# A token mix in two scaled parts: the left neighbour's share moved from GpSimd to ScalarE

## The chip, the cores and the metric

One Trainium2 chip, eight cores, each with five engines: PE (TensorE, matmuls), DVE (VectorE), ACT (ScalarE), POOL (GpSimd) and SP (SyncE, which issues the DMAs). The kernel is one launch on all eight cores; each core works on two of the 16 sequences and exchanges nothing with the others. The metric is the device time in microseconds of the slowest core, lower is better.

## What is computed

A post-norm transformer layer in fp32: `x` is (16, 1024, 512). Linear attention comes first: q, k, v by one 512 x 1536 product, RMS norm, rotary turn, ReLU features, an output product, RMS norm, residual, layer norm. Its output `x` goes through a feed-forward part whose inputs are mixed with the token before:

```python
x_prev = jnp.concatenate([zeros((B, 1, C)), x[:, :-1, :]], axis=1)
xr = mu_r * x + (1.0 - mu_r) * x_prev
xk = mu_k * x + (1.0 - mu_k) * x_prev
r = sigmoid(xr @ W_r.T)
k = square(relu(xk @ W_k.T))
out = layernorm(x + r * (k @ W_v.T))
```

`mu_r` and `mu_k` hold one number per channel.

## The kernel before, in words

A core has 2048 tokens, worked in 16 tiles of 128. The program is a list of slots, written out by hand for each engine; an engine runs its own list strictly in order and waits on semaphores that the others raise. Slots 0 to 15 make q, k and v of tile `s`; from slot 9 on the attention output of tile `n = s - 9` is made too, and its norm and residual (tile `m = s - 10`, the "tail") one slot later. From slot 16 (`MIX_START`) the feed-forward part runs in 8 blocks `b` of 256 tokens, two slots each; the attention output of tiles 7 to 15 still runs between its products, up to slot 24.

All products are made of three matmuls, with each operand split into a high part (ACT copies it, rounded) and a low part (DVE or POOL subtracts). The finished tokens `y` are turned by DVE and a round trip through DRAM, and come back as `yT`: channels on partitions, four chunks `c` of 128 channels, 257 columns, of which column 0 is the token before the block (`token_before`, POOL). The DMAs are all issued by SP.

The mix of block `b + 1` is made in the second slot of block `b` (that of block 0 in slot 16). Its steps before the change:

- POOL, `difference`: token minus left neighbour, two chunks at a time (128x512), into `diff`; two instructions per block, behind `o_rms` and `token_before` and ahead of `residual` in POOL's list (L1219).
- DVE, `mixed`: eight scalar_tensor_tensor per block of 128x256, `diff * mu + left neighbour`, four for the key product (`mix_k`, i = 0 to 3) and four for the receptance product (`mix_r`, i = 4 to 7) (L983).
- ACT, `mixed_high`: four copies of 128x512 per block (L707). The two of the key mix are in the same slot, those of the receptance mix at the head of the next slot.
- DVE, `mixed_low` for the key mix (L991), POOL, `mixed_low` for the receptance mix (L1235): two subtractions each.
- PE, `key_product` (into psum_q) waits for DVE's low parts, `receptance_product` (into psum_k) for POOL's.

Other steps that are named below: `o_norm` (DVE L955) scales the attention output of the tail tile and waits for POOL's `o_rms`; `residual` (POOL L1186) adds x to it; `o_bias` (ACT L605) writes the bias into psum_o, and PE's `o_product` adds onto it, so it waits for `o_bias`; `q_denominator` (DVE L924, L928, L931, L936) and `q_scale` (L943) prepare the next tile's q; `h_stats` and `z_stats` (L960, L962) take the row statistics; `inverse_std` and `mean_shift` (POOL L1191 to L1199) turn them into scale and shift; `sums_diag` (DVE L907) writes four diagonal tiles that PE's `sums_broadcast` (L445) reads; `receptance_low` (POOL L1228) and `mix_w_low` (DVE L861) make low parts of the weights, `z_residual` (POOL L1224) adds y to the gated output; `gate_of` (ACT L723) is the sigmoid, `z_write` and `y_write` (ACT L727) write normalised rows, `key_act` (ACT L713 to L718) squares the key product and `key_low` (DVE L996) makes its low part.

Of the kernel before, what the change touches and what calls it, by code (L numbers as in the profile page):

```python
# [25 lines left out]
ALU = mybir.AluOpType  # L26
ACT = mybir.ActivationFunctionType
# [4 lines left out]
P = 128  # L32
# [19 lines left out]
def postnorm_layer(nc, x, x_T, w_kqv, b_kqv, g_kq, w_out, b_out, g_out, w_ffn, mu_rk,  # L52
# [31 lines left out]
    def sb(name, shape, dt=F32):  # L84
        return ctx.enter_context(nc.sbuf_tensor(name, shape, dt))

    def sem(name):
        return ctx.enter_context(nc.semaphore(name))
# [21 lines left out]
    with ctx:  # L110
# [35 lines left out]

        cut = cutter(area, area_r)
        yT = cut([P, 2, KC, BLK + 1])
        diff = cut([P, KC, BLK])
        mix_k, mix_r = cut([P, KC, BLK]), cut([P, KC, BLK])  # L150
        relu_u = cut([P, PAIRS, 2, BLK])
        act_u = cut([P, PAIRS, 2, BLK])
# [20 lines left out]
        y = sb("y", [P, Y_RING, D])  # L173
        y_blocks = sb("y_blocks", [P, GROUPS, KC * SQ_SIDE])
        mu = sb("mu", [P, 2, KC])
        half = sb("half", [P, 2])


# [61 lines left out]
        p_ve, p_is, p_sh, a_yw = sem("p_ve"), sem("p_is"), sem("p_sh"), sem("a_yw")  # L240

        d_yb, y_out, y_back = sem("d_yb"), sem("y_out"), [sem("y_back0"), sem("y_back1")]
        p_c, p_d = sem("p_c"), sem("p_d")
        d_m, a_m, d_ml, p_ml = sem("d_m"), sem("a_m"), sem("d_ml"), sem("p_ml")
        t_u, a_u, a_uh, a_us, d_ul = (sem(n) for n in ("t_u", "a_u", "a_uh", "a_us", "d_ul"))
        t_r, a_g, t_w, d_z, p_z, d_zr = (sem(n) for n in ("t_r", "a_g", "t_w", "d_z", "p_z", "d_zr"))
# [337 lines left out]
        def _(act):  # L584
# [84 lines left out]
            def take_kv(seq):  # L669

                act.wait_ge(t_kv, TB * (seq + 1))
                act.wait_ge(consts_set, 1)
                need(act, t_kvT, seq)
                for g in range(HC):
                    rows = slice(g * DH, (g + 1) * DH)
                    nc.scalar.activation(kv_diag[rows, :, rows], kv_cols[rows, :, 0:DH], ACT.Copy)
                nc.scalar.activation(kv_sums[:, seq, :], kv_cols[:, :, DH], ACT.Copy).then_inc(a_kd, 1)
# [15 lines left out]
            def q_high(n):  # L693
                act.wait_ge(t_qT, n + 1)
                need(act, t_o, n - 1)
                nc.scalar.activation(qT_hi[:, n % 2], chunks(psum_t), ACT.Copy).then_inc(a_qT, 1)

            def mixed_high(b, i):

                act.wait_ge(d_m, 2 * KC * b + 2 * i + 2)  # L700
                if i < PAIRS:
                    need(act, t_u, PAIRS * b)
                else:
                    need(act, t_r, BT * b)
                hi, mix = ((xk_hi, mix_k), (xr_hi, mix_r))[i // PAIRS]
                c = 2 * (i % PAIRS)
                nc.scalar.activation(hi[:, c:c + 2], mix[:, c:c + 2], ACT.Copy).then_inc(a_m, 1)  # L707
# [90 lines left out]
            for s in range(MIX_START, SLOTS - 1):  # L798
                n, m = attn_tile(s), tail_tile(s)
                b, second = mix_slot(s)  # L800
                if s == MIX_START:
                    o_squares(m)
                    q_high(n)
                    o_bias(n)
                    take_kv(1)
                    take_transposes(1)
                    mixed_high(0, 0)
                    take_sums(1)
                    mixed_high(0, 1)
                    o_squares(n)  # L810
                    for c in range(KC):
                        fold_high(1, c)
                    mixed_high(0, 2)
                    mixed_high(0, 3)
                    for c in range(KC):
                        mix_w_high(val_hi, val_stage, val_in, a_val, c)
                    y_write(m)
                    key_act(0, 0)
                    key_act(0, 1)
                    gate_of(0)  # L820
                elif not second:
                    if n is not None:
                        q_high(n)
                        o_bias(n)
                    mixed_high(b, 2)
                    mixed_high(b, 3)
                    z_write(BT * b - 2)
                    key_act(b, 0)
                    key_act(b, 1)
                    if m is not None:  # L830
                        y_write(m)
                    if n is not None:
                        o_squares(n)
                    z_write(BT * b - 1)
                    gate_of(BT * b)
                else:
                    if n is not None:
                        q_high(n)
                        o_bias(n)
                    if b + 1 < BLOCKS:  # L840
                        mixed_high(b + 1, 0)
                        mixed_high(b + 1, 1)
                    if m is not None:
                        y_write(m)
                    if n is not None:
                        o_squares(n)
                    gate_of(BT * b + 1)
                    if b == BLOCKS - 1:
                        z_write(BT * b)

        @block.vector
        def _(dve):
# [123 lines left out]
            def mixed(b, i):  # L976

                c = i % KC
                dve.wait_ge(p_d, PAIRS * b + c // 2 + 1)
                need(dve, a_m, 2 * PAIRS * (b - 1) + i // 2 + 1)  # L980
                if i >= KC:
                    need(dve, p_ml, PAIRS * (b - 1) + c // 2 + 1)
                nc.vector.scalar_tensor_tensor(  # L983
                    out=(mix_k, mix_r)[i // KC][:, c], in0=diff[:, c], scalar=mu[:, 1 - i // KC, c:c + 1],
                    in1=yT[:, b % 2, c, 0:BLK], op0=ALU.mult, op1=ALU.add).then_inc(d_m, 1)

            def mixed_low(b, i):

# [157 lines left out]
        def _(pool):  # L1146
# [64 lines left out]
                else:  # L1211
                    nc.gpsimd.tensor_copy(yT[:, b % 2, :, 0:1], yT[:, 1 - b % 2, :, BLK:BLK + 1]).then_inc(p_c, 1)

            def difference(b, i):
                c = slice(2 * i, 2 * i + 2)
                pool.wait_ge(y_back[b % 2], Y_BACK * (b // 2 + 1))
                pool.wait_ge(p_c, b + 1)
                need(pool, d_m, 2 * KC * b)
                nc.gpsimd.tensor_tensor(diff[:, c], yT[:, b % 2, c, 1:BLK + 1], yT[:, b % 2, c, 0:BLK],  # L1219
                                        ALU.subtract).then_inc(p_d, 1)  # L1220

            def z_residual(t):
                pool.wait_ge(d_z, t + 1)
                nc.gpsimd.tensor_tensor(z[:, t % 2, :], z[:, t % 2, :], y[:, t % Y_RING, :], ALU.add).then_inc(p_z, 1)  # L1224
# [17 lines left out]
            pool.memset(kv_diag[:, :, :], 0.0).then_inc(consts_set, 1)  # L1242
            for s in range(MIX_START):
                m = tail_tile(s)
                if s >= 1:
                    q_rotate(s - 1)
                if m is not None:
                    o_rms(m)
                    residual(m)
                if m is not None:  # L1250
                    inverse_std(0, m, d_mv, p_ve, p_is)
                    mean_shift(0, m, p_is, p_sh)
                k_rotate(s)
                qk_rms(s)
            for s in range(MIX_START, SLOTS):
                m = tail_tile(s)
                b, second = mix_slot(s)
                if s == MIX_START:
                    receptance_low(0)
                    q_rotate(TILES - 1)  # L1260
                    o_rms(m)
                    token_before(0)
                    difference(0, 0)
                    difference(0, 1)
                    residual(m)
                    for c in range(1, KC):
                        receptance_low(c)
                    inverse_std(0, m, d_mv, p_ve, p_is)
                    mean_shift(0, m, p_is, p_sh)
                    for i in range(PAIRS):  # L1270
                        mixed_low(0, i)
                elif b == BLOCKS:
                    inverse_std(1, LAST, d_zm, p_zv, p_zi)
                elif not second:
                    mixed_low(b, 0)
                    if m is not None:
                        residual(m)
                    mixed_low(b, 1)
                    z_residual(BT * b - 1)
                    if m is not None:  # L1280
                        inverse_std(0, m, d_mv, p_ve, p_is)
                        mean_shift(0, m, p_is, p_sh)
                    inverse_std(1, BT * b - 1, d_zm, p_zv, p_zi)
                    mean_shift(1, BT * b - 1, p_zi, p_zh)
                else:
                    if m is not None:
                        o_rms(m)
                    if b + 1 < BLOCKS:
                        token_before(b + 1)
                        difference(b + 1, 0)  # L1290
                        difference(b + 1, 1)
                    if m is not None:
                        residual(m)
                        inverse_std(0, m, d_mv, p_ve, p_is)
                        mean_shift(0, m, p_is, p_sh)
                    z_residual(BT * b)
                    if tail_tile(s + 1) is not None:
                        o_rms(tail_tile(s + 1))
                    inverse_std(1, BT * b, d_zm, p_zv, p_zi)
                    mean_shift(1, BT * b, p_zi, p_zh)  # L1300
# [55 lines left out]
```

## Time and profile before

| | |
|---|---|
| time, median of 3 runs | 381.05 us (379.68 to 381.15) |
| the profiled execution | 380.62 us, span of its slowest core 378.8 us |
| spans of the eight cores | 375.5 to 378.8 us |
| mean granted clock of TensorE on that core | 0.981 |
| busy: PE, DVE, ACT, POOL | 350.5, 275.3, 203.8, 210.1 us |

The span goes from the first to the last instruction of a core; 1.8 us of the execution lie outside it. Busy times are of the slowest core, core 0, on which all rows were read. PE's busy time is a sum of pipelined matmuls. The attention slots end at about 183 us; the slots with the mix begin there.

### The profile page before, as it was taken

Reading aid. Unit: us, or ns where it says so; the run is one execution under the profiler, and the core shown is the slowest. Engines: PE = TensorE matmul, PEld = TensorE weight load, DVE = VectorE, ACT = ScalarE, POOL = GpSimd, SP = SyncE. Lnnn points to the kernel's source line nnn. Section 1 sums busy time; section 2 is a strip of 40 time slices with the busy share of each in tenths; the row PEclk is TensorE's granted clock in tenths of the full one; section 3 lists DMA queues with packets and bytes.
Section 4 is the critical chain, followed back from the end, with each engine's and each line's share of the span. In section 5 each row is a group of like instructions: output and inputs, shape, how many; then the busy total and the mean of one; then the engine's idle time right before and its main releaser. Section 6 shows DMA issues by size and latency. Waiting matters only on the chain. (4 is left out here: it accounts for less than half of the span.)

```text
span 378.8 us, 6403 instructions; the slowest of 8 cores (375.5 to 378.8 us)
## 1 busy us (share of the span) xinstructions
PE 350.5 (93%) x2159; PEld 285.5 (75%) x2159; DVE 275.3 (73%) x458; ACT 203.8 (54%) x399; POOL 210.1 (55%) x308
## 2 busy tenths in 40 slices
PE   5988999999999999999799999899899897999993
PEld 3866788887688888888557897786777786988973
DVE  2485666645779788987499987987897849684834
ACT  4755665456666566654667174183363473545351
POOL 1035555443336557655937287487477587647353
PEclk9998999999999999999899999999999999999997
DMA  7986111111101231145350052242331424232011
GB/s 203 323 250 169 29 29 29 30 28 55 57 1 57 58 83 29 50 144 114 116 110 0 26 112 69 68 104 73 67 99 57 84 86 93 74 85 57 30 55 55
DMA packets 54945, 30.83 MB, mean 81 GB/s; under 512 B 35584, under 2 KB 44416, under 8 KB 54912
## 3 DMA queue, kind: packets, MB, share of 16 engines
q1 hardware_dynamic: 54912, 30.42, 30.3%
q8 instruction: 17, 0.28, 0.3%
q14 instruction: 16, 0.13, 0.1%
HBM read 22.02 MB, written 8.39 MB: 80 GB/s over the span
## 5 line engine op out<-in xcount | busy, mean ns | idle before, releaser
L1151 POOL TENSOR_TENSOR area<-area 128x256 f32<-128x256 f32 x32 | 23.0, 740 | 57.0 <-DVE area L886 56.9
L1191 POOL TENSOR_SCALAR var_eps<-mean_var 128x1 f32<-128x1 f32 x32 | 10.0, 312 | 64.1 <-DVE mean_var L962 61.7
L388 PE MATMUL psum_q<-wa_hi,key_hi 128*128 128x256 f32 x128 | 37.6, 294 | 6.6 <-DVE wa_lo L991 6.6
L707 ACT ACTIVATE wa_hi<-area 128x512 fp32r<-128x512 f32 x32 | 19.6, 627 | 37.3 <-DVE area L983 37.3
L390 PE MATMUL psum_q<-wa_lo,key_hi 128*128 128x256 f32 x128 | 36.9, 289 | 0.0
L388 PE MATMUL psum_v<-wa_hi,area_r 128*128 128x512 f32 (+1 forms) x92 | 36.9, 401 | 0.0
L391 PE MATMUL psum_q<-wa_hi,key_lo 128*128 128x256 f32 x128 | 36.9, 288 | 0.0
L983 DVE SCALAR_TENSOR_TENSOR area<-area,mu 128x256 f32<-128x256 f32 x64 | 33.3, 576 | 3.7 <-POOL area L1219 3.7
L390 PE MATMUL psum_v<-wa_lo,area_r 128*128 128x512 f32 (+1 forms) x92 | 35.5, 386 | 0.0
L391 PE MATMUL psum_v<-wa_hi,area_r 128*128 128x512 f32 (+1 forms) x92 | 35.4, 385 | 0.0
L388 PE MATMUL psum_k<-wa_hi,area_r 128*128 128x512 f32 x64 | 27.5, 429 | 5.8 <-DVE wa_lo L856 3.2
L727 ACT ACTIVATE y<-h_sum,shift,inv_std 128x512 f32<-128x512 f32 x16 | 13.1, 818 | 36.3 <-POOL shift L1199 36.3
L388 PEld LDWEIGHTS psum_q<-wa_hi,key_hi 128*128 128x128 f32 x128 | 25.2, 197 | 8.0 <-issue 7.9
L1151 POOL TENSOR_TENSOR q_ring<-area 128x256 f32<-128x256 f32 x32 | 24.5, 786 | 9.5 <-DVE area L886 9.5
L388 PE MATMUL psum_o<-fold_hi,qT_hi 128*128 128x512 f32 x64 | 25.7, 402 | 2.8 <-ACT psum_o L605 2.8
L1186 POOL TENSOR_TENSOR h_sum<-h_sum,x_res 128x512 f32<-128x512 f32 x16 | 23.6, 1473 | 8.3 <-DVE h_sum L955 8.3
L1224 POOL TENSOR_TENSOR area<-area,y 128x512 f32<-128x512 f32 x15 | 22.8, 1518 | 9.3 <-DVE area L1003 9.3
L388 PE MATMUL psum_k<-wa_hi 128*128 128x512 f32 x64 | 25.5, 398 | 1.5 <-POOL wa_lo L1235 1.5
L955 DVE SCALAR_TENSOR_TENSOR h_sum<-psum_o,rms,gain_o 128x512 f32<-128x512 f32 x16 | 12.0, 751 | 20.3 <-POOL rms L1180 20.3
L391 PE MATMUL psum_k<-wa_hi,area_r 128*128 128x512 f32 x64 | 26.5, 414 | 0.0
L390 PE MATMUL psum_k<-wa_lo,area_r 128*128 128x512 f32 x64 | 26.4, 412 | 0.0
L996 DVE TENSOR_TENSOR area_r<-area,area_r 128x512 fp32r<-128x512 f32 x16 | 17.3, 1080 | 11.8 <-ACT area L718 11.8
(170 smaller groups left out, 1080.7 us busy)
## 6 DMA issues: line engine op xcount, KB each, us to landing
area<-x_T SPq DMA_DIRECT2D x16, 256.0 KB, 2.9
x_res<-x SPq DMA_DIRECT2D x16, 256.0 KB, 2.7
y_mid<-y_blocks SPq DMA_DIRECT2D x64, 64.0 KB
area<-y_mid SPq DMA_DIRECT2D x64, 64.0 KB, 2.6
out<-area SPq DMA_DIRECT2D x15, 256.0 KB, 2.0
y<-w_kqv SPq DMA_DIRECT2D x8, 256.0 KB, 6.3
y<-w_ffn SPq DMA_DIRECT2D x6, 256.0 KB, 9.9
q_ring<-w_kqv SPq DMA_DIRECT2D x4, 256.0 KB, 8.7
```

The costliest lines, as they stand in the source:

```text
L388: nc.tensor.matmul(psum, lhs_hi(c), rhs_hi(c), start=(c == 0 and not onto), stop=False, skip_group_check=onto)
L390: nc.tensor.matmul(psum, lhs_hi(c), rhs_lo(c), start=False, stop=False, skip_group_check=onto)
L391: last = nc.tensor.matmul(psum, lhs_lo(c), rhs_hi(c), start=False, stop=(c == KC - 1), skip_group_check=onto)
L707: nc.scalar.activation(hi[:, c:c + 2], mix[:, c:c + 2], ACT.Copy).then_inc(a_m, 1)
L727: nc.scalar.activation(dst, src, ACT.Identity, bias=shift[:, place, n:n + 1], scale=inv_std[:, place, n:n + 1]).then_inc(done, 1)
L955: nc.vector.scalar_tensor_tensor(out=h_sum[:, n % 2, :], in0=psum_o[:, :], scalar=rms[:, n, SO:SO + 1], in1=gain_o[:, :], op0=ALU.mult, op ...
L983: nc.vector.scalar_tensor_tensor(out=(mix_k, mix_r)[i // KC][:, c], in0=diff[:, c], scalar=mu[:, 1 - i // KC, c:c + 1], in1=yT[:, b % 2, c ...
L996: nc.vector.tensor_tensor(uT_lo[:, 2 * i:2 * i + 2], act_u[:, i], f32(uT_hi[:, 2 * i:2 * i + 2]), ALU.subtract).then_inc(d_ul, 1)
L1151: last = nc.gpsimd.tensor_tensor(parts[0][:, :, side], parts[1][:, :, side], parts[2][:, :, 1 - side], ALU.add)
L1186: nc.gpsimd.tensor_tensor(h_sum[:, n % 2, :], h_sum[:, n % 2, :], x_res[:, n % 2, :], ALU.add) \
L1191: nc.gpsimd.tensor_scalar(var_eps[:, place, n:n + 1], mean_var[:, place, n, 1:2], LN_EPS, None, ALU.add).then_inc(eps_added, 1)
L1224: nc.gpsimd.tensor_tensor(z[:, t % 2, :], z[:, t % 2, :], y[:, t % Y_RING, :], ALU.add).then_inc(p_z, 1)
```

## The change

POOL's `difference` is gone. ACT writes the left neighbour times `1 - mu` into the mix tile (`before_part`: eight activations of 128x256 per block, with a scale that is one number per partition), and DVE's `mixed` adds the token times `mu` to it in place. `1 - mu` is made once, by one small POOL instruction in slot 8. In ACT's list the four parts of the key mix stand ahead of `o_bias`, the first two of the receptance mix between the two `mixed_high` of the key mix, and the last two behind them. In slot 16 the first four stand behind `take_kv`, the others ahead of `o_squares` and the fold copies.

```diff
+            def before_part(b, i):
+                c = i % KC
+                if i == 0:
+                    act.wait_ge(y_back[b % 2], Y_BACK * (b // 2 + 1))
+                    act.wait_ge(p_c, b + 1)
...
+                need(act, a_m, 2 * PAIRS * (b - 1) + i // 2 + 1)
...
+                nc.scalar.activation((mix_k, mix_r)[i // KC][:, c], yT[:, b % 2, c, 0:BLK], ACT.Copy,
+                                     scale=mu_rest[:, 1 - i // KC, c:c + 1]).then_inc(a_p, 1)
...
                     take_kv(1)
+                    for i in range(KC):
+                        before_part(0, i)
                     take_transposes(1)
                     mixed_high(0, 0)
                     take_sums(1)
                     mixed_high(0, 1)
+                    for i in range(KC, 2 * KC):
+                        before_part(0, i)
                     o_squares(n)
...
                     if n is not None:
                         q_high(n)
+                    if b + 1 < BLOCKS:
+                        for i in range(KC):
+                            before_part(b + 1, i)
+                    if n is not None:
                         o_bias(n)
                     if b + 1 < BLOCKS:
                         mixed_high(b + 1, 0)
+                        for i in range(KC, KC + 2):
+                            before_part(b + 1, i)
                         mixed_high(b + 1, 1)
+                        for i in range(KC + 2, 2 * KC):
+                            before_part(b + 1, i)
...
             def mixed(b, i):
-                dve.wait_ge(p_d, PAIRS * b + c // 2 + 1)
-                need(dve, a_m, 2 * PAIRS * (b - 1) + i // 2 + 1)
...
+                mix = (mix_k, mix_r)[i // KC][:, c]
+                dve.wait_ge(a_p, 2 * KC * b + i + 1)
                 nc.vector.scalar_tensor_tensor(
-                    out=(mix_k, mix_r)[i // KC][:, c], in0=diff[:, c], scalar=mu[:, 1 - i // KC, c:c + 1],
-                    in1=yT[:, b % 2, c, 0:BLK], op0=ALU.mult, op1=ALU.add).then_inc(d_m, 1)
+                    out=mix, in0=yT[:, b % 2, c, 1:BLK + 1], scalar=mu[:, 1 - i // KC, c:c + 1],
+                    in1=mix, op0=ALU.mult, op1=ALU.add).then_inc(d_m, 1)
...
-            def difference(b, i):
...
+                if s == TB:
+                    pool.wait_ge(out_in, 4 * 16)
+                    nc.gpsimd.tensor_scalar(mu_rest[:, :, :], mu[:, :, :], -1.0, 1.0, ALU.mult, ALU.add).then_inc(p_mu, 1)
...
                     token_before(0)
-                    difference(0, 0)
-                    difference(0, 1)
                     residual(m)
...
                         token_before(b + 1)
-                        difference(b + 1, 0)
-                        difference(b + 1, 1)
                     if m is not None:
                         residual(m)
```

## Rows read from the trace of the kernel before

**Rows 1.** The page's busy times: engine, us, share, instructions.

```profile
PE 350.5 (93%) x2159; PEld 285.5 (75%) x2159; DVE 275.3 (73%) x458; ACT 203.8 (54%) x399; POOL 210.1 (55%) x308
```

**Rows 2.** PE's waits, 160 to 379 us: us in total, times, longest.

```profile
PE psum_q L388 <- DVE wa_lo L991: 6.6, 4, 2.2
...
PE psum_k L388 <- POOL wa_lo L1235: 1.5, 4, 0.5
PE psum_k L445 <- DVE k_diag L907: 0.8, 1, 0.8
```

**Rows 3.** Windows: stretch, its us, busy us per engine, PE's clock, DMA.

```profile
244.20:270.90 26.70, 24.08 (x128) 19.88 (x129) 22.56 (x39) 13.00 (x24) 18.36 (x25) 1.00 0.33 80
...
319.40:323.00 3.60, 3.58 (x20) 3.60 (x21) 3.60 (x6) 1.82 (x3) 2.87 (x3) 0.63 0.62 97
```

**Rows 4.** Timeline of POOL and DVE in slot 16: start, us, instruction.

```profile
185.37 2.04 POOL L1219 TENSOR_TENSOR area<-area 128x512 f32<-128x512 f32 x2
187.36 1.28 POOL L1186 TENSOR_TENSOR h_sum<-h_sum,x_res 128x512 f32<-128x512 f32 x1
187.84 4.60 DVE L907 TENSOR_SCALAR k_diag<-ident,kv_sums 128x128 f32<-128x128 f32 x4 [0.67 <-ACT kv_sums L677]
189.84 2.51 POOL L1228 TENSOR_TENSOR wa_lo<-q_ring,wa_hi 128x512 fp32r<-128x512 f32 x2
...
203.95 2.98 DVE L861 TENSOR_TENSOR wa_lo<-area,wa_hi 128x512 fp32r<-128x512 f32 x2
...
207.45 1.28 DVE L861 TENSOR_TENSOR wa_lo<-area,wa_hi 128x512 fp32r<-128x512 f32 x2
```

**Rows 5.** Groups of ACT by form: shapes, count, busy us, mean ns of one.

```profile
L707 ACT ACTIVATE wa_hi<-area 128x512 fp32r<-128x512 f32 x32 | 19.6, 627 | 37.3 <-DVE area L983 37.3
...
L667 ACT ACTIVATE area<-area,rms 128x512 f32<-128x512 f32 x16 | 11.4, 713 | 5.3 <-PE psum_kv L423 3.1 <-POOL rms L1172 2.3
...
L677 ACT ACTIVATE kv_sums<-psum_kv 128x4 f32<-128x4 f32 x2 | 0.3, 174 | 0.0
```

**Rows 6.** Timeline of all engines in slot 19, second of block 1.

```profile
234.89 0.75 DVE L955 SCALAR_TENSOR_TENSOR h_sum<-psum_o,rms,gain_o 128x512 f32<-128x512 f32 x1 [2.50 <-POOL rms L1180]
235.13 2.05 POOL L1219 TENSOR_TENSOR area<-area 128x512 f32<-128x512 f32 x2
235.67 0.60 ACT L605 ACTIVATE psum_o<-bias_o 128x512 f32<-128x512 f32 x1
236.31 1.41 DVE L924 SCALAR_TENSOR_TENSOR q_prod<-q_ring,k_sum 128x512 f32<-128x512 f32 x1
236.67 0.40 PE L388 MATMUL psum_o<-fold_hi,qT_hi 128*128 128x512 f32 x1
237.13 1.75 POOL L1186 TENSOR_TENSOR h_sum<-h_sum,x_res 128x512 f32<-128x512 f32 x1
238.48 0.43 DVE L931 SCALAR_TENSOR_TENSOR den<-rms,den 128x16 f32<-128x16 f32 x1
240.47 0.84 DVE L983 SCALAR_TENSOR_TENSOR area<-area,mu 128x256 f32<-128x256 f32 x2
```

**Rows 7.** All instructions of L931: count, ns shortest, median, longest.

```profile
L931 DVE SCALAR_TENSOR_TENSOR den<-rms,den x16: 174/430/580, 98.2 to 291.7; 128x16 f32<-128x16 f32 x16
```

**Rows 8.** Timeline of DVE and ACT in slots 25 to 27.

```profile
313.09 0.75 DVE L955 SCALAR_TENSOR_TENSOR h_sum<-psum_o,rms,gain_o 128x512 f32<-128x512 f32 x1 [2.50 <-POOL rms L1180]
314.41 3.47 DVE L983 SCALAR_TENSOR_TENSOR area<-area,mu 128x256 f32<-128x256 f32 x4
...
332.11 0.82 ACT L727 ACTIVATE area<-area,shift,inv_std 128x512 f32<-128x512 f32 x1 [2.67 <-POOL shift L1199]
332.83 0.58 ACT L723 ACTIVATE area<-psum_k 128x512 f32<-128x512 f32 x1
333.42 2.44 DVE L983 SCALAR_TENSOR_TENSOR area<-area,mu 128x256 f32<-128x256 f32 x4 [1.27 <-POOL area L1219]
335.77 1.47 DVE L991 TENSOR_TENSOR wa_lo<-area,wa_hi 128x512 fp32r<-128x512 f32 x2
```

More of the change, by code:

```diff
@@ L148, in postnorm_layer @@
         yT = cut([P, 2, KC, BLK + 1])
-        diff = cut([P, KC, BLK])
+        cut([P, KC, BLK])
         mix_k, mix_r = cut([P, KC, BLK]), cut([P, KC, BLK])
@@ L175, in postnorm_layer @@
         mu = sb("mu", [P, 2, KC])
+        mu_rest = sb("mu_rest", [P, 2, KC])
         half = sb("half", [P, 2])
@@ L242, in postnorm_layer @@
         d_yb, y_out, y_back = sem("d_yb"), sem("y_out"), [sem("y_back0"), sem("y_back1")]
-        p_c, p_d = sem("p_c"), sem("p_d")
+        p_c, p_mu, a_p = sem("p_c"), sem("p_mu"), sem("a_p")
         d_m, a_m, d_ml, p_ml = sem("d_m"), sem("a_m"), sem("d_ml"), sem("p_ml")
@@ L696, in q_high @@
                 nc.scalar.activation(qT_hi[:, n % 2], chunks(psum_t), ACT.Copy).then_inc(a_qT, 1)
+            def before_part(b, i):
[3 more added lines that the diff above has]
+                    act.wait_ge(p_c, b + 1)
+                    if b == 0:
+                        act.wait_ge(p_mu, 1)
+                        act.wait_ge(p_qr, TILES)
+                need(act, a_m, 2 * PAIRS * (b - 1) + i // 2 + 1)
+                if i < KC:
+                    need(act, d_ml, PAIRS * (b - 1) + c // 2 + 1)
+                else:
+                    need(act, p_ml, PAIRS * (b - 1) + c // 2 + 1)
+                nc.scalar.activation((mix_k, mix_r)[i // KC][:, c], yT[:, b % 2, c, 0:BLK], ACT.Copy,
+                                     scale=mu_rest[:, 1 - i // KC, c:c + 1]).then_inc(a_p, 1)
             def mixed_high(b, i):
@@ L978, in mixed @@
                 c = i % KC
-                dve.wait_ge(p_d, PAIRS * b + c // 2 + 1)
-                need(dve, a_m, 2 * PAIRS * (b - 1) + i // 2 + 1)
-                if i >= KC:
-                    need(dve, p_ml, PAIRS * (b - 1) + c // 2 + 1)
+                mix = (mix_k, mix_r)[i // KC][:, c]
+                dve.wait_ge(a_p, 2 * KC * b + i + 1)
                 nc.vector.scalar_tensor_tensor(
-                    out=(mix_k, mix_r)[i // KC][:, c], in0=diff[:, c], scalar=mu[:, 1 - i // KC, c:c + 1],
-                    in1=yT[:, b % 2, c, 0:BLK], op0=ALU.mult, op1=ALU.add).then_inc(d_m, 1)
+                    out=mix, in0=yT[:, b % 2, c, 1:BLK + 1], scalar=mu[:, 1 - i // KC, c:c + 1],
+                    in1=mix, op0=ALU.mult, op1=ALU.add).then_inc(d_m, 1)
             def mixed_low(b, i):
@@ L1212, in token_before @@
                     nc.gpsimd.tensor_copy(yT[:, b % 2, :, 0:1], yT[:, 1 - b % 2, :, BLK:BLK + 1]).then_inc(p_c, 1)
-            def difference(b, i):
[L1215 to L1220, printed above, removed]
             def z_residual(t):
```

## The prediction

> **What bounds the kernel now.** I read the busy times first, then PE's waits, then the timeline of one block on every engine, then the stretches where that pattern breaks. PE is busy for 93% of the span [rows 1], so the reader should look for the waits that are left. From 160 us on the key product waits four times for DVE's low part, 6.6 us in all with one of 2.2, the receptance product four times for POOL's low part, 1.5 us, and the sums of slot 16 for DVE's `k_diag`, 0.8 us [rows 2]. All of this lies in the slots with the mix. One block there takes 26.70 us with 24.08 of PE [rows 3], so PE has some 2.6 us to spare per block. What sets the period is a ring through the other engines: `h_stats` on DVE, shift on POOL, `y_write` and `o_squares` on ACT, `o_rms` on POOL, then DVE from `o_norm` without a break to the next block's low parts, which PE awaits. A saving counts if it shortens this ring, and a delay of PE counts only beyond its spare time.
>
> The rows of slot 19 show what POOL's two differences do to DVE. `q_denominator` begins at 236.31 and takes 1.41 us: the difference pair runs to 237.18, and it ends 0.54 us after that. `residual` behind them needs 1.75 us [rows 6], where it takes 1.28 in slot 16 [rows 4]. While `residual` runs, the 16-column L931 takes 0.43 us [rows 6], where its shortest is 0.17 [rows 7]. In slot 16 the four small `k_diag` take 4.60 us and end at 192.44, 0.09 us behind POOL's last subtraction (192.35) [rows 4]. DVE instructions of this kind seem to wait until the POOL instruction in progress is over. The Trainium skill, "SBUF — State Buffer", section "SBUF: two separate sides", says that a port pair shared by GpSimd and a VectorE instruction with two SBUF inputs is locked for a whole instruction, not divided. The trace agrees, with the 4.60 us for `k_diag`. Were it divided, `q_denominator` would gain about 0.15 us more in each of the three slots below, and the sum would be 377.7 by that and 378.2 by the lock.
>
> **The price of a part.** ACT has no 128x256 row before. 512 columns take 627 ns and 4 columns 174 [rows 5]: 0.89 ns a column, so 400 ns for 256. A scale per partition costs 713 - 627 = 86 ns [rows 5], so one part takes 0.485 us. The next instruction starts 0.10 us before the end of the one before it (332.11 + 0.82 against 332.83 [rows 8]), so parts follow each other in 0.39 us. Lower bound 0.30 (no price for the scale), upper 0.53 (no cheaper than 512 columns without it). I take 0.39, as it uses the nearest rows for length and for scale. DVE's `mixed` is of the same form as before and keeps its 0.42 us (0.84 for two without POOL [rows 6]). The one POOL instruction for `1 - mu` lies in slot 8, where PE is not held by POOL; some 0.3 us there cost nothing, and if that cover were gone, 0.3.
>
> **Slot 16: -1.3 us.** The differences of block 0 (185.37 to 187.41 [rows 4]) go. `residual` cannot use all 2.04 us of that, since it waits for `o_norm`, which ends while the first difference runs; I take 1.0 to 1.3 us for POOL's row of subtractions and so for `k_diag`, and PE's 0.8 us wait for it [rows 2] closes. The first four parts run while ACT waits for PE. The other four (1.6 us) stand ahead of the fold copies; as what precedes them comes about 1.2 us early, I estimate the rest of ACT's list, and `key_act` in it, 0.4 us late (bounds 0 and 1.6). The next stall is then DVE's two value low parts, 2.98 us beside the differences of block 1 against 1.28 for the later two [rows 4]: 1.7 us less. 0.4 late and 1.7 early leave 1.3 us at the start of the ring. Bounds: 0.8 if only PE's first wait goes, 1.7 if ACT absorbs its parts.
>
> **Slots 19, 21, 23: -0.37 each, -1.1 us.** `residual` starts just after `o_norm` (235.64 [rows 6]), by my estimate at 235.7, and ends at 237.0 by its 1.28 us. `q_denominator` then ends at 237.0 + 0.55 = 237.55 instead of 237.72 and gains 0.15, a little less in slot 23. L931 no longer meets `residual` and gains 0.43 - 0.17 = 0.26. Slot 17 gains nothing: there `residual` had been clear of the differences already. The price is on PE: `o_bias` moves behind four parts, 4 x 0.39 = 1.56 us later. Before, `o_product` began at 236.67 without a wait, 0.40 us after the end of `o_bias` (235.67 + 0.60) [rows 6]; so it now starts 1.2 to 1.56 us late, and I take 1.3. Queued behind `o_bias` on ACT are only `mixed_high`, which wait for DVE anyway. PE takes the 1.3 us out of its wait for the key low part, (6.6 - 2.2) / 3 = 1.47 us [rows 2]; the 0.4 us that DVE is earlier make that wait 1.07, and what is over, 0.2 us, comes out of PE's other spare time, 2.62 - 1.47 [rows 2, 3]. So this costs nothing; without that cover it is 1.3 us per block. The data that the parts wait for are those of the differences, which started at 235.13 [rows 6] without holding anyone.
>
> **Slot 25: -1.1 us.** There is no attention tile and DVE waits for nothing but locks: four `mixed` take 3.47 us, 314.41 to 317.88 [rows 8], behind the second difference and `residual`. Now only `residual` is in the way: from just behind 313.84 [rows 8] to 315.2. Then 4 x 0.40 with the first one released at 315.2 give 316.8. The four parts are written by 315.0, in time. PE's longest wait (2.2 us) shrinks to 1.1. Behind that wait the granted clock is 0.63 in the mean of 3.6 us [rows 3], so for the most part the lower of its two levels (1.2 and 2.4 GHz); should it stay at the upper one, PE would get ahead and then wait for POOL's receptance low part, which follows DVE, so I count only 0.2 us for it and leave that out of the sum.
>
> **Slots 27 and 29: +0.3 each, +0.6 us.** Here ACT comes late. `gate_of` frees ACT at 333.31 (332.83 + 0.58 - 0.10 [rows 8]); four parts follow to 334.87, one `mixed_high` (0.53) to 335.40, two more parts to 336.18, and only then the second `mixed_high`, which ends at 336.81. DVE's second low part follows and ends at 337.5 by 0.7 us; before it ended at 337.24 [rows 8]. The 0.3 us reach `gated`, the receptance mix, `z_stats`, POOL's `mean_shift` and `mixed_low`, for which PE already waits up to 0.5 us [rows 2]. By 0.30 us a part this is -0.2, by 0.53 it is +1.1.
>
> **Sum.** -1.3 - 1.1 - 1.1 + 0.6 = -2.9 us: 380.6 becomes 377.7 for the profiled execution. The median shown, 381.05, lies 0.4 above that execution, so 381.05 - 2.9 = 378.15, as 378.2. A part's price enters some 16 times in a row (six parts in each of two tail slots, four in slot 16): by 0.30 the sum is -4.3, by 0.53 it is -0.7.
>
> **Rivals.**
> - ACT gives it back. Parts cost 0.53 or wait more than counted: -0.7, 380.4. For it: ACT's list is strict, and the tail has no spare; against it: the columns are half.
> - The late `o_product` becomes the bound in blocks 2 to 4. Then -1.1 becomes 0: 379.3. For it: 1.3 + 0.4 is more than 1.47; against it: PE has further spare behind the key product.
> - Slower: a part is much dearer on ACT. By 16 parts in a row the change turns at 0.39 + 2.9 / 16 = 0.57 us a part, and is slower by 1.9 us from 0.69 on. The nearest row is `z_write`, with two numbers per partition and 512 columns, at 0.72 from start to start [rows 8]: +2.4, 383.4. Against it: half the columns and one number.
> - Slower, by the clock: each new wait of 1.1 to 1.3 us lowers it as the one of 2.2 us did, 3.6 us at 0.63, 1.3 us lost each time. Blocks 2 to 4 would then gain nothing (+1.1) and three tail places lose 1.3 each (+3.9): +2.1, 383.1. Against it: a block with a wait of 1.5 us at its edge shows 1.00 [rows 3].
> - The change removes no wait: POOL's other work keeps DVE as busy as now. Only the 0.6 us remain: 381.7.
>
> **How the numbers follow.** Forecast 0.50, ACT gives back 0.20, `o_product` 0.12, dear parts 0.08, clock 0.05, no wait removed 0.05. Half a percent, about what a measurement of this kernel tells from no change, is 1.9 us: faster means below 379.1. That holds nearly all of the forecast and some of the `o_product` case: 0.56. Within it lie the give-back, the rest of that case and the last rival: 0.33. Slower are the dear parts and the clock with some more: 0.11. The range goes from the lower price of a part (376.75) to past the give-back, 381.4, with 0.15 left out above and less below. The forecast's own range is 376.7 to 379.5.
>
> **What would show it.** In the profile after: the new ACT group at 0.47 to 0.50 us; `k_diag` ending near 191.4 with no wait of PE behind it; L924 still at 1.3 and L931 at 0.17 in slots 19 and 21; a new wait of PE for `o_bias` of about 1.3 us in three blocks, with the key product's wait nearly gone; a period of 26.3 instead of 26.7; the first `mixed` four of slot 25 at 2.4 us; the wait of the last two receptance products for POOL at about 0.8. It is wrong if the parts take over 0.6 us, if the period does not shrink, or if `mixed` waits for ACT outside the tail.

## The result

| | |
|---|---|
| changed kernel, median of 4 runs | 376.49 us (376.00 to 377.48) |
| before, median of 4 runs beside it | 380.37 us (379.57 to 381.15) |
| ratio | 0.9898, 95% interval 0.9866 to 0.9930 |
| the profiled execution | 376.00 us, span of its slowest core (core 3) 374.2 us |

The change makes the kernel faster by 3.9 us in these runs, where 2.9 were forecast; the time lies 0.2 us below the forecast range. Later, beside other runs of the kernel before, the same kernel took 378.31 us (ratio 0.9923) and 378.51 us (0.9912). In the runs of e5, e6 and e7, and of the kernel before beside them, cores 0 to 3 had a lower granted clock, so these three are read on cores 4 to 7 by their traces, and no ratio of them is given.

The changed kernel's rows that follow are of core 3. First the page's busy times (engine, us, share, instructions), which answer to [rows 1]: ACT has 24 us more, POOL 18 less, DVE 6 less.

```profile
PE 347.8 (93%) x2159; PEld 282.0 (75%) x2159; DVE 269.1 (72%) x458; ACT 227.8 (61%) x463; POOL 191.6 (51%) x293
```

PE's waits from 160 us on (us in total, times, longest) answer to [rows 2]. The wait for `k_diag` is gone and the key product waits once instead of four times. In their place stand three new waits for `o_bias`: 6.0 us in four, of which 2.81 is the one in slot 16 that was there before, so 1.05 each. The receptance product waits longer for POOL's low part.

```profile
PE psum_o L389 <- ACT psum_o L606: 6.0, 4, 2.8
PE psum_k L389 <- POOL wa_lo L1255: 3.3, 5, 1.2
PE psum_t L470 <- DVE q_scaled L973: 1.7, 3, 0.6
PE psum_q L389 <- DVE wa_lo L1019: 1.0, 1, 1.0
```

To place the gain, PE's timeline is cut at landmarks that every run has: the first matmul that waits for `o_bias` in slot 16, then the first matmul of each key product. Four of them, from PE's timeline (start, us, instruction): slot 16's first matmul and key products 1, 4 and 5, where key product `b` is that of block `b`:

```profile
185.42 0.47 PE L389 MATMUL psum_o<-fold_hi,qT_hi 128*128 128x512 f32 x1 [2.81 <-ACT psum_o L606]
...
215.49 0.36 PE L389 MATMUL psum_q<-wa_hi,key_hi 128*128 128x256 f32 x1
...
293.50 0.35 PE L389 MATMUL psum_q<-wa_hi,key_hi 128*128 128x256 f32 x1
...
314.25 0.36 PE L389 MATMUL psum_q<-wa_hi,key_hi 128*128 128x256 f32 x1 [1.00 <-DVE wa_lo L1019]
```

The same landmarks of the kernel before (its core 0) are 186.73, 218.22, 297.46 and 319.42. The end is that of the core's span, 374.2 and 378.8 us. Stage by stage, in us:

| from, to | before | changed | difference | forecast |
|---|---|---|---|---|
| slot 16's first matmul to key product 1 | 31.49 | 30.07 | -1.42 | -1.3 |
| key product 1 to 4 (slots 19, 21, 23) | 79.24 | 78.01 | -1.23 | -1.1 |
| key product 4 to 5 (slot 25) | 21.96 | 20.75 | -1.21 | -1.1 |
| key product 5 to the end (slots 27, 29) | 59.38 | 59.95 | +0.57 | +0.6 |
| slot 16's first matmul to the end | 192.07 | 188.78 | -3.29 | -2.9 |

The last line is the same on nearly every core: 191.95 to 192.08 us on six of eight cores before, 188.65 to 188.86 on all eight after. What lies ahead of the first landmark is not: it begins between 183.54 and 186.73 us before, and between 183.54 and 185.42 after, with means over the eight cores of 184.9 and 184.8.

Slot 16, on the timelines of POOL, DVE and ACT (answers to [rows 4]): `residual` waits for `o_norm` and POOL's subtractions end at 189.73; the four `k_diag` end at 190.00, which is 4.58 us behind the first landmark instead of 5.71. The four parts take 1.70 us, so (1.70 - 0.50) / 3 = 0.40 from start to start. The value low parts take 1.29 us instead of 2.98.

```profile
184.72 1.28 POOL L1214 TENSOR_TENSOR h_sum<-h_sum,x_res 128x512 f32<-128x512 f32 x1 [0.81 <-DVE h_sum L985]
...
187.21 2.52 POOL L1248 TENSOR_TENSOR wa_lo<-q_ring,wa_hi 128x512 fp32r<-128x512 f32 x2
...
186.38 1.70 ACT L713 ACTIVATE area<-area,mu_rest 128x256 f32<-128x256 f32 x4
...
186.52 3.48 DVE L937 TENSOR_SCALAR k_diag<-ident,kv_sums 128x128 f32<-128x128 f32 x4 [0.67 <-ACT kv_sums L678]
...
202.90 1.29 DVE L891 TENSOR_TENSOR wa_lo<-area,wa_hi 128x512 fp32r<-128x512 f32 x2
```

Slot 19 (answers to [rows 6]): `residual` starts 0.08 us after `o_norm` and ends at 234.25; L954, the L924 of before, ends 0.54 us later. It takes 1.25 us instead of 1.41, and L961 (before L931) 0.17 instead of 0.43. ACT's four parts stand ahead of `o_bias`.

```profile
232.13 0.75 DVE L985 SCALAR_TENSOR_TENSOR h_sum<-psum_o,rms,gain_o 128x512 f32<-128x512 f32 x1 [2.50 <-POOL rms L1208]
...
233.54 1.25 DVE L954 SCALAR_TENSOR_TENSOR q_prod<-q_ring,k_sum 128x512 f32<-128x512 f32 x1
...
235.55 0.17 DVE L961 SCALAR_TENSOR_TENSOR den<-rms,den 128x16 f32<-128x16 f32 x1
...
232.96 1.29 POOL L1214 TENSOR_TENSOR h_sum<-h_sum,x_res 128x512 f32<-128x512 f32 x1 [0.72 <-DVE h_sum L985]
...
232.79 1.70 ACT L713 ACTIVATE area<-area,mu_rest 128x256 f32<-128x256 f32 x4
234.39 0.59 ACT L606 ACTIVATE psum_o<-bias_o 128x512 f32<-128x512 f32 x1
```

Slots 25 and 27 (answers to [rows 8]): the first four mixes of slot 25 take 2.30 us instead of 3.47. In slot 27 DVE waits 1.52 us for ACT's first part and 0.63 us for the second `mixed_high`, ahead of which stand two more parts.

```profile
310.41 2.30 DVE L1011 SCALAR_TENSOR_TENSOR area<-area,mu 128x256 f32<-128x256 f32 x4
...
328.64 1.69 DVE L1011 SCALAR_TENSOR_TENSOR area<-area,mu 128x256 f32<-128x256 f32 x4 [1.52 <-ACT area L713]
330.36 0.69 DVE L1019 TENSOR_TENSOR wa_lo<-area,wa_hi 128x512 fp32r<-128x512 f32 x1
331.68 0.69 DVE L1019 TENSOR_TENSOR wa_lo<-area,wa_hi 128x512 fp32r<-128x512 f32 x1 [0.63 <-ACT wa_hi L725]
...
328.11 1.70 ACT L713 ACTIVATE area<-area,mu_rest 128x256 f32<-128x256 f32 x4
329.71 0.62 ACT L725 ACTIVATE wa_hi<-area 128x512 fp32r<-128x512 f32 x1
330.23 0.90 ACT L713 ACTIVATE area<-area,mu_rest 128x256 f32<-128x256 f32 x2
331.03 0.62 ACT L725 ACTIVATE wa_hi<-area 128x512 fp32r<-128x512 f32 x1
```

Windows of the changed kernel (answers to [rows 3]): from key product 2 to 3 with 24.13 us of PE in 26.22, and the stretch behind the wait of slot 25, now 1.0 us long, where the granted clock stays at 1.00 instead of 0.63.

```profile
241.06:267.28 26.22, 24.13 (x132) 19.75 (x129) 22.09 (x39) 16.02 (x32) 15.86 (x23) 1.00 0.32 82
...
314.25:321.45 7.20, 5.99 (x48) 5.81 (x49) 5.71 (x10) 4.20 (x9) 5.30 (x8) 1.00 0.50 82
```

### The profile page after: what moved, and what is told of

It is laid out like the page before. It is cut to its first block, busy times and chain, and to the rows that moved or that the text cites. A ratio compares the mean times of both kernels' runs of the same rounds, so it can differ in the third digit from the quotient of the medians.

```text
span 374.2 us, 6445 instructions; the slowest of 8 cores (372.4 to 374.2 us)
## 1 busy us (share of the span) xinstructions
PE 347.8 (93%) x2159; PEld 282.0 (75%) x2159; DVE 269.1 (72%) x458; ACT 227.8 (61%) x463; POOL 191.6 (51%) x293
## 4 chain that ended last, share of the span: by engine, by line
PE 41%; DVE 21%; issue 16%; POOL 13%; ACT 8%; DVEq 0%; POOLq 0%; ACTq 0%
DVE area L1011 4%; PE psum_k L389 4%; PE psum_k L392 4%; PE psum_k L391 4%; PE psum_v L389 4%; PE psum_q L389 3%; PE psum_q L392 3%; PE psum_q L391 3%; PE psum_v L391 3%; PE psum_v L392 3%; POOL inv_std L1222 3%; DVE stats L990 3%; DVE q_prod L954 2%; POOL area L1244 2%; PE psum_o L389 2%
## 5 line engine op out<-in xcount | busy, mean ns | idle before, releaser
L1011 DVE SCALAR_TENSOR_TENSOR area<-area,mu 128x256 f32<-128x256 f32 x64 | 30.6, 533 | 4.4 <-ACT area L713 4.4
L389 PE MATMUL psum_k<-wa_hi,area_r 128*128 128x512 f32 x64 | 26.5, 414 | 5.1 <-DVE wa_lo L886 3.7
L1214 POOL TENSOR_TENSOR h_sum<-h_sum,x_res 128x512 f32<-128x512 f32 x16 | 22.0, 1376 | 14.3 <-DVE h_sum L985 14.3
L713 ACT ACTIVATE area<-area,mu_rest 128x256 f32<-128x256 f32 x64 | 27.9, 499 | 0.0
L389 PE MATMUL psum_q<-wa_hi,area_r 128*128 128x512 f32 x64 | 25.8, 403 | 0.7 <-DVE wa_lo L886 0.7
```

Source lines behind the costliest of these rows:

```text
L389: nc.tensor.matmul(psum, lhs_hi(c), rhs_hi(c), start=(c == 0 and not onto), stop=False, skip_group_check=onto)
L713: nc.scalar.activation((mix_k, mix_r)[i // KC][:, c], yT[:, b % 2, c, 0:BLK], ACT.Copy, scale=mu_rest[:, 1 - i // KC, c:c + 1]).then_inc(a ...
L1011: nc.vector.scalar_tensor_tensor(out=mix, in0=yT[:, b % 2, c, 1:BLK + 1], scalar=mu[:, 1 - i // KC, c:c + 1], in1=mix, op0=ALU.mult, op1=A ...
L1214: nc.gpsimd.tensor_tensor(h_sum[:, n % 2, :], h_sum[:, n % 2, :], x_res[:, n % 2, :], ALU.add) \
```

## The experiments

Two questions: is the mechanism the forecast one, and why is the measured gain a microsecond larger? "To the end" below is the time from slot 16's first matmul to the end of a core.

**e1, the changed kernel again.** No edit.

> The changed kernel itself, timed again, to see how much of the result is the kernel and how much is the draw of the runs. Theory A (the forecast's mechanism alone): from the first matmul that waits for o_bias in slot 16 to the end a core takes 188.8 us on every core, against 192.0 before, so the change is worth 3.2 us; what lies ahead of that matmul is unchanged and scatters by core and run between 183.5 and 186.7 us. Ratio 0.9915 within 0.9895 to 0.9935. Theory B (the change also shortens the slots before the mix, by 0.7 us, as the median of 3.9 us would want): the mean over the eight cores of that matmul's start is 184.2 or less against 184.9 before, and the ratio is 0.990 or less.

Measured: 378.31 us (6 runs, 377.46 to 378.88) against 381.74 (15 runs, 379.71 to 383.84), ratio 0.9923 (0.9901 to 0.9945). Ratios and intervals are those on record; here and below they differ by up to 0.002 from the quotient of the two medians, which is 0.9910 here. To the end 188.67 to 188.86 us on seven cores, 189.96 on one. The first landmark begins between 184.2 and 188.3, 185.7 in the mean, so 0.9 us later than in the first profile of the same kernel. Theory A holds: from the first landmark on the kernel repeats to 0.1 us on seven cores, and the start moves the time of the slowest core by more than a microsecond.

**e2, idle differences.** POOL computes the differences where it did, and the mix does not read them.

```diff
+                if i == 2 * KC - 1:
+                    dve.wait_ge(p_d, PAIRS * (b + 1))
...
                         token_before(b + 1)
+                        difference(b + 1, 0)
+                        difference(b + 1, 1)
```

> POOL computes the two differences per block again at their old place, but nobody reads them; DVE waits for them only ahead of the last of its eight mixes, when they are long done. The output is the same. Theory A (the gain is that DVE no longer meets these instructions on POOL): slot 16 loses 2.4 us against the changed kernel, slots 19, 21 and 23 lose 0.4 each, slot 25 loses 1.6, slots 27 and 29 some 0.3 each; from slot 16's first matmul to the end about 194.6 us instead of 188.8, so slower than before by 2 to 3 us, ratio 1.006. L924 1.4 us and the 16-column L931 0.43 us again. Theory B (the gain is that the mix's inputs come earlier or from a less loaded engine): 188.8 stays, ratio 0.991.

Measured: ratio 1.0022 (1.0001 to 1.0044), to the end 193.54 to 193.67 us on six of eight cores. This bears out theory A in kind, though 194.6 us and a ratio of 1.006 were expected: one idle instruction pair per block on POOL takes the whole gain away and 1.5 us more. On core 0 key product 1 to 4 takes 79.20 us and 4 to 5 takes 21.94, as the kernel before did (79.24 and 21.96); the 1.5 us more lie in slot 16 (0.6) and behind key product 5 (1.0), where ACT still makes the parts. Stage by stage against the changed kernel it costs 2.0 us up to key product 1, 1.2 in blocks 2 to 4, 1.2 in slot 25 and 0.4 behind it; I had expected 2.4, 1.2, 1.6 and 0.6. The rows of core 0, timelines of DVE and POOL: `q_denominator` is back at 1.42 and L961 at 0.42 us, with the differences in front of `residual` on POOL, and `residual` at 1.73. The four `k_diag` are back at 4.60. In blocks 2 to 4 the rows of `q_denominator` and L961 account for the loss: 0.17 + 0.25 us of the 0.4 per block. In slot 16 the pair also puts POOL's own row of subtractions 1.3 us later, and `k_diag`, which runs beside that row, ends 1.1 us later.

```profile
185.42 4.60 DVE L937 TENSOR_SCALAR k_diag<-ident,kv_sums 128x128 f32<-128x128 f32 x4 [0.67 <-ACT kv_sums L678]
...
234.48 1.42 DVE L954 SCALAR_TENSOR_TENSOR q_prod<-q_ring,k_sum 128x512 f32<-128x512 f32 x1
...
236.65 0.42 DVE L961 SCALAR_TENSOR_TENSOR den<-rms,den 128x16 f32<-128x16 f32 x1
...
233.31 2.04 POOL L1248 TENSOR_TENSOR area<-area 128x512 f32<-128x512 f32 x2
235.31 1.73 POOL L1216 TENSOR_TENSOR h_sum<-h_sum,x_res 128x512 f32<-128x512 f32 x1
```

**e3, the bias ahead of the parts.**

```diff
-                    if b + 1 < BLOCKS:
-                        for i in range(KC):
-                            before_part(b + 1, i)
                     if n is not None:
                         o_bias(n)
                     if b + 1 < BLOCKS:
+                        for i in range(KC):
+                            before_part(b + 1, i)
                         mixed_high(b + 1, 0)
```

> In the second slot of a block o_bias goes back ahead of ACT's first four parts. Theory A (the ring through DVE, POOL and ACT sets the period, and PE pays the late o_product out of its spare time): PE's wait for o_bias in blocks 2 to 4 (1.05 us each) goes, the wait for the key low part comes back with about 1 us, the period stays at 26.2 us, from slot 16's first matmul to the end 188.8 us, ratio 0.9915. Theory B (the late o_product holds the kernel): the period falls by up to 1 us in three blocks, 185.6 to 187.5 us, ratio 0.983 to 0.988.

Measured: ratio 0.9913 (0.9886 to 0.9940), to the end 188.66 to 188.92 us on all cores, periods 25.62, 26.23, 26.23. Theory A holds: PE's waits change place and the period does not move. PE's waits, core 0: for `o_bias` only the 2.8 us of slot 16 are left, for the key low part there are four waits again, three of them of 1.1 us.

```profile
PE psum_q L389 <- DVE wa_lo L1018: 4.3, 4, 1.1
PE psum_k L389 <- POOL wa_lo L1254: 3.3, 5, 1.2
PE psum_o L389 <- ACT psum_o L606: 2.8, 1, 2.8
```

**e4, the order in the tail.**

```diff
+                        if n is None:
+                            mixed_high(b + 1, 1)
                         for i in range(KC, KC + 2):
                             before_part(b + 1, i)
-                        mixed_high(b + 1, 1)
+                        if n is not None:
+                            mixed_high(b + 1, 1)
```

> In the slots without an attention tile (25, 27, 29) the second mixed_high of the key mix goes ahead of parts 5 to 8. Theory A (ACT's two parts between the two mixed_high make DVE's second low part late, which travels to PE's receptance product): DVE's wait of 0.63 us ahead of that low part goes, PE's waits for POOL's receptance low part in blocks 6 and 7 (0.78 and 0.76) fall to 0.1 to 0.2, 1.2 to 1.3 us less: 187.5 us from slot 16's first matmul to the end, ratio 0.988. Theory B (the tail's period is set elsewhere, by POOL's chain or by PE): 188.8 us.

Measured: ratio 0.9881 (0.9855 to 0.9907), to the end 187.34 to 187.64 us on seven cores, 188.75 on one: 1.3 us less than the changed kernel. Theory A holds. On DVE's timeline of slot 27 (core 0) the two low parts follow each other without a wait; in PE's waits the five for POOL's low part fall from 3.3 to 1.8 us in three.

```profile
330.64 1.36 DVE L1022 TENSOR_TENSOR wa_lo<-area,wa_hi 128x512 fp32r<-128x512 f32 x2
```

```profile
PE psum_k L389 <- POOL wa_lo L1258: 1.8, 3, 1.2
```

**e5, the turn ahead of `q_denominator`.**

```diff
                     if n is not None:
                         q_low(n)
+                    if s - Y_LAG < TILES:
+                        y_transpose(s - Y_LAG)
+                    if n is not None:
                         if n + 1 < TILES:
                             q_denominator(n + 1)
                             q_scale(n + 1)
-                    if s - Y_LAG < TILES:
-                        y_transpose(s - Y_LAG)
```

> In the second slots DVE turns the finished tile (y_transpose, one SBUF input) ahead of q_denominator instead of behind q_scale; everything else as in the changed kernel. Theory A (L924 waits for POOL's residual, whole, and the ring through DVE sets the period): the turn takes the place of that wait, L924 falls from 1.25 to 0.7 us in slots 17, 19, 21 and 23, the ring gets 0.6 us shorter in each, the periods of blocks 2 to 4 fall from 25.6, 26.2, 26.2 to 25.0, 25.6, 25.6 and from slot 16's first matmul to the end it takes 186.4 us instead of 188.8; ratio 0.985. Theory B (L924 is slow for another reason, as its two SBUF inputs): it stays at 1.25 us and the turn only changes place: 188.8 us.

Measured on cores 4 to 7: to the end 186.42 to 186.51 us on three of them, 187.73 on the fourth; key product 1 to 4 in 25.01 + 25.63 + 25.67 = 76.31 us, 1.7 less than the changed kernel, and 0.5 less in the next stage (both on core 5). Theory A holds, to 0.1 us. DVE's and POOL's timelines of slot 19, core 5: the turn runs beside `residual` and is not slowed (all 16 turns take 0.70 to 0.71 us); L954, behind it, takes 0.65 us.

```profile
234.03 0.70 DVE L1002 STREAM_TRANSPOSE y_blocks<-y 128x512 f32<-128x512 f32 x1
234.65 0.65 DVE L954 SCALAR_TENSOR_TENSOR q_prod<-q_ring,k_sum 128x512 f32<-128x512 f32 x1
...
233.44 1.28 POOL L1215 TENSOR_TENSOR h_sum<-h_sum,x_res 128x512 f32<-128x512 f32 x1 [0.72 <-DVE h_sum L985]
```

**e6, all three moves** (the edits of e3, e4 and e5 together).

> o_bias ahead of the parts, the second mixed_high of the tail ahead of parts 5 to 8, and the turn ahead of q_denominator, all in one kernel. If the three act in different places they add up: 0 from the first, 1.1 from the second, 2.4 from the third if theory A of that run holds: 185.3 us from slot 16's first matmul to the end, ratio 0.982. If the late o_product begins to hold PE once the ring is shorter, this kernel gains more over the turn alone than the 1.1 us of the tail.

Measured on cores 4 to 7: to the end 184.98 to 185.24 us. The moves add up (188.8 - 1.3 - 2.35 = 185.15), so by this sum moving the bias adds nothing even with the shorter ring; the two other moves without it were not run. It does bring key product 2 forward: 24.45 us behind key product 1 instead of the 25.0 of e5, but key product 4 to 5 then takes 20.75 us instead of 20.2, and the end stays where the ring puts it.

**e7, a constant scale.** The parts are made with 0.25 in place of `1 - mu`, so another mix is computed.

```diff
-                                     scale=mu_rest[:, 1 - i // KC, c:c + 1]).then_inc(a_p, 1)
+                                     scale=0.25).then_inc(a_p, 1)
```

> The parts are written with the constant scale 0.25 instead of 1 - mu per partition; so this kernel computes another mix, with the same instructions. Theory A (a part costs 0.40 us from start to start, 0.09 of it for the scale per partition, and six parts in a row set the tail slots): one part takes 0.41 us instead of 0.50, 0.31 from start to start; slot 16 gains 0.3 to 0.4 us, slots 27 and 29 gain 0.5 each, blocks 2 to 4 nothing: 187.4 to 187.6 us instead of 188.8, ratio 0.988. Theory B (the tail's delay comes from the order of waits and not from the length of a part): 188.8 us, with the part shorter all the same.

Measured on cores 4 to 7: to the end 187.45 to 187.55 us, 1.3 less than the changed kernel, with 0.4 of it up to key product 1, nothing in the blocks and 0.8 from key product 5 on. Theory A holds; the tail gains a little less than the 1.0 expected. Over all parts (count; shortest, median, longest ns; first and last start), the first row is of this kernel, the second of the changed one; the scale per partition costs 498 - 404 = 94 ns.

```profile
L713 ACT ACTIVATE area<-area x64: 400/404/420, 186.0 to 347.9; 128x256 f32<-128x256 f32 x64
```

```profile
L713 ACT ACTIVATE area<-area,mu_rest x64: 492/498/512, 186.4 to 349.6; 128x256 f32<-128x256 f32 x64
```

**e8 and e9, the three moves and the changed kernel on one chip.**

> The kernel with all three moves again, for its time. By the traces it takes 185.1 us from slot 16's first matmul to the end, against 188.8 for the changed kernel and 192.0 before; with the same start that is 3.7 us less than the changed kernel and 6.9 less than before: ratio 0.982, within 0.979 and 0.985. If moves in the mix also changed the time of the start, the ratio would lie outside of that.

> The changed kernel a third time, beside the kernel with the three moves. If the two earlier results of 3.9 and 2.9 us differ by the draw of the start alone, this one lies between 2.2 and 4.2 us (ratio 0.989 to 0.9942), and from slot 16's first matmul to the end every core again takes 188.8 us, but for one that loses some 1.2 us in slot 16 or the first products. If the changed kernel has a start of its own, the mean over the cores of that matmul's beginning is below 184.5 us.

Measured: the three moves 374.67 us (373.51 to 375.02), ratio 0.9822 (0.9787 to 0.9857); the changed kernel 378.51 (377.39 to 379.20), ratio 0.9912 (0.9878 to 0.9946); before 381.5 (10 runs). To the end 185.07 to 185.28 us on five cores of the first, 186.4 to 186.7 on the other three; 188.68 to 188.88 on seven of the second, 190.05 on one. The first landmark of the changed kernel begins at 185.7 us in the mean again. Both land where the traces put them, and the version with three moves beats both kernels: its six runs all lie below the seven of the changed kernel.

## Why the prediction missed the time, point by point

- **What bounds the kernel: right.** The ring holds, and PE's delays are paid from its spare time. e3 shows it by moving 1.05 us of wait from one product to the next without touching the period.
- **The lock between POOL and DVE: right, and shown.** e2 brings the slow rows back with an instruction that nobody reads, e5 takes the wait away by putting another instruction into it. In the changed kernel L954 ends 0.54 us after `residual`, as it ended 0.54 us after the differences before; free of POOL it takes 0.65 (e5). The 0.16 us that it gained is what I had put to the lock, not the 0.3 of a shared port. That an instruction of POOL holds such an instruction of DVE whole is what the Trainium skill states ("SBUF — State Buffer", "SBUF: two separate sides"), and these rows agree. The prediction set the 4.60 us of `k_diag` beside that rule, but `k_diag` has one full tile as input and a scalar per partition; the row for two SBUF inputs is L954.
- **The price of a part: right.** 0.499 us and 0.40 from start to start, against 0.485 and 0.39. e7 bears out how often it enters: 0.09 us less per part gave 1.3 us, so some 14 times against my 16.
- **Slot 16 (-1.3), slots 19 to 23 (-1.1), slot 25 (-1.1), the tail (+0.6): right in place and sign**, with -1.42, -1.23, -1.21 and +0.57. Three gains were each 0.1 us short; together the sum should have been -3.3 instead of -2.9. In slot 16, measured from the first landmark, the value low parts start 0.26 us later, behind ACT's late `key_act`, where I had put 0.4, and take 1.69 us less: 1.43. The 0.2 us of the clock that I left out were 0.03: key product 5 to 6 takes 18.21 us before and 18.18 after.
- **The late `o_product`: right, smaller.** 1.05 us instead of 1.3. From the end of `o_norm`, `o_bias` ends 1.47 us later than before, not 1.56, and PE is ready for `o_product` 0.17 us later than it was.
- **What failed: the step from the sum to the time.** I set the sum against 381.05, the median of three runs, and let the range go only over the price of a part. The time of a run also carries the start of its slowest core, which the change does not touch and for which I put nothing, without a reason. From the forecast of 378.15 to the 376.49 measured it is 1.7 us. Of these 0.7 is the reference, which came out at 380.37 beside the changed kernel, and 0.4 is the mis-sized sum. The 0.6 us left are of the kind that the start makes: in the two first profiles the first landmark begins at the same mean (184.9 and 184.8), but on the slowest core at 186.73 before and at 185.42 after. The record has the span of every core for all runs of the changed kernel. In its first four the slowest core lies 1.05 us above the mean of the eight (374.82 against 373.77 on average), in e1 and e9 1.8 us (376.47 against 374.7), as in the profile before (378.8 against 377.0). So the first four runs were a lucky draw. The two repeats give 0.9923 and 0.9912, and the traces' 3.2 to 3.3 us would be 0.9915. That they took 378.3 and 378.5, near the forecast, is luck as well, as the kernel before took 381.7 and 381.5 beside them. A range with one microsecond more at either end for the start would have been the honest one.
- **The rivals.** Dear parts, the clock and no wait removed are excluded by the rows above: 0.40 us a part, a clock of 1.00 behind each new wait, and the key product's waits that fell from 6.6 to 1.0 us. ACT giving gain back is what the tail does, in the size that the sum had for it.

Left open is why the start scatters. It lies in the first 186 us, ahead of everything that was changed but for the one POOL instruction in slot 8 (0.20 us), and no run here shows its cause.

## What to carry to other kernels

Where two engines lock each other out, look for which instruction stands beside which: an instruction that runs beside the other engine unslowed, put into the wait, gave 2.35 us for a change of order (e5), against 3.3 us for taking whole instructions off the other engine. In an engine's strict list, new work belongs behind whatever another engine is waiting for (e4, 1.3 us), and a wait that PE could pay from its spare time cost nothing (e3). Read a gain of one percent from a landmark behind the noisy start to the end, core by core: here that was steady to 0.1 us on most cores, while the time of the slowest core moved by more than one.

## What the runs showed of the hardware

- Beside the steady cores a few lose some 1.2 us in one piece ahead of key product 0: one core in e1, e4 and e9, three in e8, none in e3. In e1 it is core 3: from slot 16's first matmul to key product 0 it takes 10.09 us where core 0 takes 8.90. Windows of core 3 show TensorE at the lower level (0.50 to 0.52) for 6 us behind the wait of 2.8 us in slot 16:

```profile
184.94:187.00 2.06, 2.06 (x5) 1.67 (x6) 1.40 (x3) 2.01 (x8) 2.06 (x3) 0.50 0.85 266
187.00:189.00 2.00, 2.00 (x6) 1.52 (x6) 2.00 (x2) 0.60 (x2) 2.00 (x2) 0.50 0.38 133
189.00:191.00 2.00, 2.00 (x9) 1.60 (x8) 2.00 (x6) 0.00 (x0) 0.25 (x1) 0.52 0.50 113
```

  and windows of core 0 of the same execution show the upper one throughout the third stretch:

```profile
188.31:190.30 1.99, 1.99 (x5) 1.60 (x6) 1.32 (x3) 1.94 (x8) 1.99 (x3) 0.51 0.88 256
190.30:192.30 2.00, 2.00 (x8) 1.53 (x7) 2.00 (x2) 0.67 (x2) 2.00 (x2) 0.63 0.66 161
192.30:194.30 2.00, 2.00 (x10) 1.15 (x9) 2.00 (x6) 0.94 (x2) 0.32 (x1) 1.00 0.45 112
```

- Waits of 1.0 to 1.2 us in the blocks and the tail left the clock at 1.00, where the 2.2 us of slot 25 before had been followed by 0.63 [rows 3]. The gain of that is small, 0.03 us from key product 5 to 6, since the receptance product then waits 1.2 us for POOL. What makes the clock fall behind one wait and stay behind another, and what keeps core 3 of e1 at the lower level longer than core 0, is not shown.
